# A chunk's state product in a Mamba-2 mixer: from one float32 matmul to three matmuls of rounded halves

**Trace summary.** One profiled execution on the slowest core, in us unless ns is written; L12 is line 12 of the kernel. 1 busy time (PEld: TensorE's weight loads), 2 busy tenths in 40 slices (PEclk: granted clock), 3 DMA queues, 4 the chain that ended last, 5 costly groups with the idle time before them and its releaser, 6 DMA issues.

```text
span 1038.6 us, 17553 instructions
## 1 busy us (share of the span) xinstructions
PE 990.3 (95%) x5256; PEld 802.6 (77%) x5256; DVE 888.4 (86%) x1376; ACT 673.4 (65%) x1269; POOL 725.2 (70%) x681
## 2 busy tenths in 40 slices
PE   5899999999999999999999999999999778999994
PEld 4678888888888888888888888888888656777883
DVE  6879898989888888888888979798989998888887
ACT  3767676766767676757675767666755636787753
POOL 4357676777677767767776677576764865999996
PEclk9999999999999999999999999999999988999998
DMA  6256746564655556656655574657455621222212
GB/s 233 81 130 177 185 121 160 144 161 125 148 153 139 137 144 170 143 132 159 165 135 129 160 171 131 131 154 177 124 119 142 135 82 32 71 64 78 71 52 81
DMA packets 291869, 136.28 MB, mean 131 GB/s; under 512 B 169792, under 2 KB 260032, under 8 KB 291776
## 3 DMA queue, kind: packets, MB, share of 16 engines
q1 hardware_dynamic: 291776, 135.17, 50.4%
HBM read 111.52 MB, written 23.59 MB: 130 GB/s over the span
## 4 chain that ended last, share of the span: by engine, by line
PE 83%; DVE 8%; POOL 4%; issue 2%; ACT 1%; DMA 1%; SPq 0%; DVEq 0%; POOLq 0%; ACTq 0%
PE pair L587 19%; PE pair L589 19%; PE pair L588 19%; PE pair L697 6%; PE pair L772 5%; PE pair L773 5%; PE pair L705 5%; PE pair L714 4%; POOL xin L1264 3%; PE pair L682 1%; DVE ln_st L1285 1%; POOL d_acc L1264 1%; DVE acc L1318 1%; PE pair L658 1%; DVE oacc L1550 1%
## 5 line engine op out<-in xcount | busy, mean ns | idle before, releaser
L587 PE MATMUL pair<-xT_hi,w_hi 128*128 128x512 f32 x640 | 255.9, 400 | 4.0 <-DVE xc L1339 4.0
L589 PE MATMUL pair<-xT_hi,w_lo 128*128 128x512 f32 x640 | 250.4, 391 | 0.0
L588 PE MATMUL pair<-xT_lo,w_hi 128*128 128x512 f32 x640 | 250.1, 391 | 0.0
L1318 DVE SCALAR_TENSOR_TENSOR acc<-pair,par,acc 128x511 f32<-128x511 f32 (+2 forms) x288 | 213.8, 747 | 22.9 <-ACT acc L872 15.8
L906 ACT ACTIVATE cumb<-cumb,tab 128x128 f32<-128x128 f32 x512 | 155.9, 390 | 0.4 <-DMA cumb<-cum_dram 0.4
L1182 POOL TENSOR_TENSOR zbuf<-ybuf,gate 128x512 f32<-128x512 f32 x64 | 83.1, 1299 | 102.5 <-DVE ybuf L1492 94.9
L587 PEld LDWEIGHTS pair<-xT_hi,w_hi 128*128 128x128 f32 x640 | 120.7, 189 | 28.2 <-issue 5.1
L589 PEld LDWEIGHTS pair<-xT_hi,w_lo 128*128 128x128 f32 x640 | 120.5, 188 | 25.9
L588 PEld LDWEIGHTS pair<-xT_lo,w_hi 128*128 128x128 f32 x640 | 120.8, 189 | 23.5
L872 ACT ACTIVATE acc<-pair,par 128x512 f32<-128x512 f32 x96 | 74.5, 776 | 60.9 <-PE pair L589 55.8
L1196 POOL TENSOR_TENSOR z_lo<-zbuf,z_hi 128x512 fp32r<-128x512 f32 x64 | 83.4, 1303 | 40.8 <-ACT z_hi L994 40.7
(11 more groups left out here) (156 smaller groups left out, 2215.8 us busy)
## 6 DMA issues: line engine op xcount, KB each, us to landing
cumb<-cum_dram SPq DMA_DIRECT2D x64, 512.0 KB, 6.4
xs_dram<-xc SPq DMA_DIRECT2D x80, 256.0 KB, 3.7
w_raw<-in_win SPq DMA_DIRECT2D x72, 256.0 KB, 3.2
land<-xs_dram SPq DMA_DIRECT2D x256, 64.0 KB, 2.9
ecum<-ecum_dram SPq DMA_DIRECT2D x96, 128.0 KB, 3.9
wo_raw<-in_wo SPq DMA_DIRECT2D x30, 256.0 KB, 4.1
f_q<-in_gu_q SPq DMA_DIRECT2D x14, 512.0 KB, 3.5
f_q<-in_dn_q SPq DMA_DIRECT2D x14, 256.0 KB, 2.6
```

Source lines behind the costliest of these rows:

```text
L587: nc.tensor.matmul(o, l_hi, r_hi, start=first, stop=False)
L588: nc.tensor.matmul(o, l_hi, r_lo, start=False, stop=False)
L589: return nc.tensor.matmul(o, l_lo, r_hi, start=False, stop=final)
L1318: last = nc.vector.scalar_tensor_tensor(out=acc[:, k % 2, d:L], in0=bank[BANKS[n]][:, 0:L - d], scalar=par[:, u // NB, p0 + TAPS - 1 - d:p ...
```

**Timings so far.**

| what | value |
|---|---|
| median of 3 runs | 1040.61 us (1039.24 to 1040.97) |
| the profiled execution | 1040.53 us, span 1038.6 us |
| granted TensorE clock, mean | 0.987 |
| TensorE matmul busy | 990.3 us (95%) |
| VectorE busy | 888.4 us (86%) |
| GpSimd busy | 725.2 us (70%) |
| ScalarE busy | 673.4 us (65%) |

**Task.**

```python
proj = einsum('bld,pd->blp', hidden, in_proj_w)        # gate, x, B, C, dt
xBC = silu(causal_conv4(proj[..., gate_end:dt_start]))  # 64 heads x 64, 8 groups x 128
def step(state, inp):
    dA_t, dtx_t, B_t, C_t = inp
    state = state * dA_t[..., None, None] + dtx_t[..., None] * B_t[:, :, None, :]
    y_t = einsum('bhpn,bhn->bhp', state, C_t)
    return (state, y_t)
y = scan(step) + x * D
yn = y * rsqrt(mean(y * y over a group) + EPS) * norm_weight * silu(gate)
out = einsum('bli,di->bld', yn, out_proj_w)
```

**Change tried.** The product `btok` x `xw` is no longer one float32 matmul (which the trace shows as two records) but three F32R matmuls of halves. ScalarE copies `xw` and `btok` to `xw_hi` and `b_hi`, and GpSimd subtracts them to get `xw_lo` and `b_lo`, each for the next chunk and at given places in the two lists. On TensorE the product now stands behind the next chunk's B and C product. GpSimd, before it writes `xw` anew, waits for the halves to be made instead of for the product, and so does VectorE before it writes `btok`. `btok` now lies in the place of the constant `tri`. The function `split_product` was there already.

```diff
+        btok = con[:, 1, :]
...
-        btok = sb("btok", [P, NS], F32, mix)
+        b_hi = sb("b_hi", [P, NS], F32R, mix)
...
+        b_lo = sb("b_lo", [P, NS], F32R, mix)
+        xw_hi = sb("xw_hi", [P, HG * HD], F32R, mix)
+        xw_lo = sb("xw_lo", [P, HG * HD], F32R, mix)
...
+                    nxt = following(b, c, u, more)
+                    if nxt and c < NC - 1:
+                        by_token(*nxt, q + 1)
                     if c < NC - 1:
-                        pe.wait_ge(xw_done, nd + 1)
-                        pe.wait_ge(bt_done, nd + 1)
+                        pe.wait_ge(xw_hi_done, nd + 1)
+                        pe.wait_ge(xw_lo_done, nd + 1)
+                        pe.wait_ge(b_hi_done, nd + 1)
+                        pe.wait_ge(b_lo_done, nd + 1)
                         if not (in_last_unit(q) and c > 0):
                             wait(pe, oacc_done, q - 1)
-                        nc.tensor.matmul(B_OP[:], btok[:], xw[:].rearrange("p h d -> p (h d)"),
-                                         start=True, stop=True).then_inc(dh_done, 1)
+                        split_product(B_OP[:], b_hi[:], b_lo[:], xw_hi[:], xw_lo[:], True, True).then_inc(dh_done, 1)
                     if c == NC - 1 and more:
                         for n in SLOTS[c][0]:
                             project(gn, bn, n, u + 1)
                         by_token(bn, 0, u + 1, q + 1)
-                    else:
-                        if nxt := following(b, c, u, more):
-                            by_token(*nxt, q + 1)
-                        for n in SLOTS[c][0] if more else []:
+                    elif more:
+                        for n in SLOTS[c][0]:
                             project(gn, bn, n, u + 1)
...
+            def state_high(nd):
+
+                act.wait_ge(xw_done, nd + 1)
+                wait(act, dh_done, nd)
+                nc.scalar.activation(xw_hi[:], xw[:].rearrange("p h d -> p (h d)"), ACT.Copy).then_inc(xw_hi_done, 1)
+
+            def operand_high(nd):
+
+                wait(act, dh_done, nd)
+                act.wait_ge(bt_done, nd + 1)
+                nc.scalar.activation(b_hi[:], btok, ACT.Copy).then_inc(b_hi_done, 1)
...
+                    if nxt and nxt[1] < NC - 1:
+                        state_high(nxt[2] * (NC - 1) + nxt[1])
                     if last_group(g):
                         for t in tiles_in_part(3, [b * NC + c - 1]):
                             copy_x2(t)
...
                         second_pass(2, u + 1)
                     elif more:
                         slot(SLOTS[c][0][1:], bn, u + 1)
+                    if nxt and nxt[1] < NC - 1:
+                        operand_high(nxt[2] * (NC - 1) + nxt[1])
...
-                    wait(pool, dh_done, nd)
+                    wait(pool, xw_hi_done, nd)
+                    wait(pool, xw_lo_done, nd)
                     nc.gpsimd.tensor_tensor(xw[:], xdt[:], over(WE, u, c), ALU.mult).then_inc(xw_done, 1)
...
+            def state_low(nd):
+
+                pool.wait_ge(xw_hi_done, nd + 1)
+                nc.gpsimd.tensor_tensor(xw_lo[:], xw[:].rearrange("p h d -> p (h d)"), xw_hi[:].bitcast(F32), ALU.subtract
+                                        ).then_inc(xw_lo_done, 1)
+
+            def operand_low(nd):
+
+                pool.wait_ge(b_hi_done, nd + 1)
+                nc.gpsimd.tensor_tensor(b_lo[:], btok, b_hi[:].bitcast(F32), ALU.subtract).then_inc(b_lo_done, 1)
...
                     if nxt:
                         state_terms(*nxt, q + 1)
                         skip_term(*nxt, q + 1)
+                        if nxt[1] < NC - 1:
+                            state_low(nxt[2] * (NC - 1) + nxt[1])
                     pool.wait_ge(z_hi_done, q + 1)
                     wait(pool, op_done, q)
                     nc.gpsimd.tensor_tensor(z_lo[:], zbuf[:], z_hi[:].bitcast(F32), ALU.subtract).then_inc(z_lo_done, 1)
+                    if nxt and nxt[1] < NC - 1:
+                        operand_low(nxt[2] * (NC - 1) + nxt[1])
...
-                wait(dve, dh_done, u * (NC - 1) + c)
-                nc.vector.transpose(btok[:], land[:, CT, :]).then_inc(bt_done, 1)
+                wait(dve, b_hi_done, u * (NC - 1) + c)
+                wait(dve, b_lo_done, u * (NC - 1) + c)
+                nc.vector.transpose(btok, land[:, CT, :]).then_inc(bt_done, 1)
```

More of the change, by code:

```diff
@@ L205, in mixer_and_ffn @@
         ms_done, oacc_done = sem("ms_done"), sem("oacc_done")
+        xw_hi_done, xw_lo_done, b_hi_done, b_lo_done = (
+            sem(n) for n in ("xw_hi_done", "xw_lo_done", "b_hi_done", "b_lo_done"))
         dx_done, xw_done, hd_done, z_done, ysum_half, ysum, r_done = (
@@ L972, in split_output @@
                     split_wo(g + 1, [k for k in range(CT) if WO_AT[k] == st][turn])
+            def state_high(nd):
[6 more added lines that the diff above has]
+                nc.scalar.activation(b_hi[:], btok, ACT.Copy).then_inc(b_hi_done, 1)
+            state_high(0)
+            operand_high(0)
             def body(g):
@@ L1170, in _ @@
             skip_term(0, 0, 0, 0)
+            state_low(0)
+            operand_low(0)
             for k in range(CT):
```

**After the run.** New time over old: 1.0095, so slower.

The changed kernel takes 1050.35 us (median of 4 runs, 1048.69 to 1052.04), the kernel before 1040.78 us in the same session: ratio 1.0095, 95% interval 1.0082 to 1.0107. It is slower by 9.6 us, where 6 us less were forecast.

The account below looks back on a forecast made before the run. The prediction took TensorE to set the pace in the mixer, its matmuls following without a gap. From 1040.6 us it took off 7.7 for cheaper products and added 1.5 for waiting: about 1034.4 us, range 1031.5 to 1038.5.

Parts of the forecast that it names:

- The cheaper product: On TensorE in the mixer: three rounded matmuls take 0.69 us for 0.86, saving 0.17 in 48 chunks, 8.2 us.
- Neither engine is full, and most of this falls into idle time: ScalarE (65% busy) and GpSimd (70%) make the halves, about 0.63 and 1.30 us per chunk plus B's, mostly while idle.
- The last unit, counted as three products that give nothing back: In the last unit TensorE is not packed, so three of 48 savings may vanish: 8.2 us becomes 7.7.
- The tight place at the start of a unit: Where units meet, GpSimd's low halves end about 512.5 us, wanted at 512.44: some 1.5 us over 15 units.
- The way to the other side: GpSimd's row, with VectorE's wait, late 0.7 us in units' first chunks, 0.1 elsewhere: costs 13 us; slower: chance 0.08.
- The B and C product moved ahead: On TensorE, the B and C product goes ahead of the changed product without growing and hides a 0.2 us wait.

**Why the prediction was wrong.**

The forecast was 1034.4 us; the kernel took 1050.35 us against 1040.78. The main cause of the outcome is the making of the halves in the first and the last unit of the mixer, where the new entries stand in the way in the lists of GpSimd and ScalarE: with the three products of the first unit back in float32 the kernel took 1042.03 us, with the three of the last unit back 1044.04 us, and with both back 1037.72 us, faster than before. So six products of 48 carry a loss of 12.6 us. The other 42 are a gain: with all 48 in float32 in the new place the kernel took 1041.62 us.

- **The cheaper product, forecast at 0.17 us less each: right.** It takes 0.70 us of TensorE in place of 0.86. With GpSimd's subtractions left out, the 42 products of the middle units won 8.0 us, 0.19 us each, and that kernel took 1036.77 us.
- **"Neither engine is full, and most of this falls into idle time": wrong, and the step that failed.** It was argued from busy shares of the whole span (65% and 70%) and a stretch in the middle of the mixer; no row of the first unit stands behind it. There GpSimd had no idle time between 62.7 and 77 us: 19 us without work lay ahead of it, and then fourteen operations without a gap, the work for the second chunk among them. TensorE was busy without a wait in that stretch too, so that whatever came late held it up. The high half came 2.4 us after it was wanted, the halves were 1.7 us of work, and `zbuf` went from 69.70 to 74.16 us. TensorE then waited 3.4 us for the low half of B, 1.3 us for the mean of squares and 1.0 us for `ysq`, and the unit ended 6.2 us late. With two of the four subtractions for the output weights moved into GpSimd's wait, `zbuf` started 2.7 us earlier and the kernel took 1046.68 us, but TensorE's 3.4 us stayed.
- **The last unit, counted as three products that give nothing back: wrong.** "TensorE is not packed" was read as a zero, but where another engine is the slow one, new entries in the lists around it cost. ScalarE's copy of the transposed x stood behind the new high half, which waits up to 3.8 us for GpSimd; VectorE, busy for 36.6 of the unit's 38.7 us before, waited 4.1 us for that copy in place of 1.2. The unit lost 4.4 us, and still 3.7 us with no low halves made, but only 0.2 us with its three products back in float32.
- **The tight place at the start of a unit, forecast at 0.1 to 0.2 us of waiting: right in place, mis-sized.** The low half of B ends at 468.3 us there and the product starts at 468.55, 0.46 us behind the start of the B and C product, against 0.24 us where no low halves are made. That 0.22 us eats up the whole gain of that chunk: one such chunk (from 168.63 us) takes 10.65 us, before 10.60, and 10.41 without low halves. Against the kernel without low halves this came to 3.4 us over the 14 middle units, where the term was 1.5. Their second chunks lost another 2.6 us, for which the sum had nothing. Most of it fell into three chunks, as at 430 us, where TensorE waited 0.6 us for the low half of B; in the chunk before, VectorE had waited 2.5 us for B's blocks from memory, and GpSimd's row stood late after it. The middle units won 1.9 us in place of 8.0.
- **The way to the other side** that the forecast named, 1046 us, had the mechanism (GpSimd's row of halves is late) but put it into every unit's first chunk; it is the ends that cost the most.
- **The B and C product moved ahead "without growing, hiding a wait of 0.2 us": no gain.** With all products in float32 in the new place the kernel took 1041.62 us, about 1 us more than before.

In the kernels with low halves this gain of the middle units differed from trace to trace, from 0.1 us (both ends put back) to 3.7 (the last unit put back), so that its size is known only roughly.

What stays open: how the 4.4 us of the last unit divide between ScalarE's wait and GpSimd's longer list once both are there, as no run moved the copy of the transposed x alone; and why putting back the first unit gave 8.3 us where its trace shows 6.3 in the mixer. Behind the mixer the program is the same in all kernels, but from there to the end the traces take 190.3 us (before), 191.3 (after) and 189.4 (first unit put back). The granted clock of its first 20 us was lowest where it took longest (in the same order: start and end, length, TensorE busy and count, granted clock, share of the DMA engines, GB/s):

```profile
848.30:868.30 20.00, 15.32 (x62) 0.83 0.08 27
857.00:877.00 20.00, 16.55 (x56) 0.70 0.08 26
850.70:870.70 20.00, 16.55 (x64) 0.83 0.07 26
```

In the last unit it was 0.91 before and 0.83 after, so TensorE ran at 1.2 in place of 2.4 GHz for a larger part of it. That alone is no main cause there: with all products in float32 the clock was 0.87 and the unit took 38.8 us, with only the first unit put back 0.88 and 43.4 us. How much of the 9.6 us the clock is was not measured by itself.

**What to carry to other kernels.**

An engine's idle share over the span is no allowance for new work: look at its list in the first and the last round of a pipelined loop. There it may have no gap at all, as GpSimd between 62.7 and 77 us, or another engine may set the pace, as VectorE in the last unit. When a helper's operation is put into an in-order list, its wait counts as much as its duration, so ask what stands behind it: a copy of 0.63 us that waited 3.7 us held up a later stage here. Where a change wins in the steady loop and loses at the ends, it can be made in the steady loop alone; with 6 of 48 products left as they were, this one went from 0.95% slower to 0.3% faster.

**What was not expected of the hardware.**

More waiting in the last unit may cost twice. By stretches of 10 us (start and end, length, TensorE busy and count, granted clock, DMA share, GB/s), the kernel before and then the kernel after:

```profile
820.00:830.00 10.00, 7.31 (x50) 1.00 0.62 157
820.00:830.00 10.00, 8.42 (x45) 0.76 0.59 134
```

The lower clock comes behind two waits of TensorE, 1.1 us for the mean of squares and 2.1 us for the low half of B, between 815 and 818.8 us, and the output matmuls then start 0.43 us apart in place of 0.23, up to 824.9 us (they are not quite the same matmuls as before in that stretch, as the work has shifted). Also, the subtraction of 128x512 takes GpSimd 1.30 us and that of 128x128 takes 0.46 us, a quarter of the elements at a third of the time: small pieces are dear on it.
